# A metaformer layer on one core: normalisation as (x + negative mean) * root with a chain of 13 operations, and the order of product, index and statistics in the odd steps of the second pass

## The chip, the cores and the metric

The kernel runs on one core of a Trainium2 chip. The metric is the time of one execution on the device in microseconds (us); smaller is better. The engines are named as in the profile: PE is TensorE, DVE is VectorE, ACT is ScalarE, POOL is GpSimd, SP is SyncE, which here only issues DMAs. Each engine works through its own instructions in order and waits on semaphores for the others.

## The reference

The input x is (1, 512, 512, 128) in fp32. Two layers of work follow on it.

```
n = (x - mean(x)) / sqrt(var(x) + 1e-6)                # over the 128 channels
a = sigmoid((n @ Wa1 + ba1) * (n @ Wa2 + ba2))          # 16 channels
b = sigmoid((n @ Wb1 + bb1) * (n @ Wb2 + bb2))
z = einsum('bikc,bkjc->bijc', a, b)
x = x + sigmoid(n @ Wg + bg) * ((LN(z) * g2 + b2) @ Wz + bz)

t = x as (512, 512, 128);  m = (t - mean(t)) / sqrt(var(t) + 1e-5)
logits = m @ gate_w.T + gate_b                          # 64 experts
top 8 tokens of each expert over dim 0 of the softmax, an expert MLP on
their pooled rows, its output scattered back and added
x = t + that
```

The second layer has one batch entry of 262144 tokens, so each of the 64 experts picks 8 tokens out of all of them.

## The kernel before

Rows i of x lie on the 128 partitions, 4 blocks of them, and a *group* is 8 columns (GT = 8) of one block: a tile of 128 x 8 x 128. There are 256 groups and two passes over them, then a tail for the chosen tokens.

**First pass** (`body1` of each engine; 16 groups, u = 0 to 15, to a body, the bodies r = 0 and 1 and the last ones written out and those between in a hardware loop on DVE, ACT, POOL and SP; PE's code is written out in full). SP loads a group into one of 8 buffers `x_in`. In step n, DVE takes the statistics of group n with 8 `bn_stats` (L875). For two groups together, in the even step behind them, DVE computes the root and the shift of the normalisation in a chain of small operations on 128 x 16 numbers (`norm_op`, operations 0 to 13: `spread_op` L825 to L830, the mean L842, `root_op` L807 to L820, and L848), one between each two `bn_stats`. Each waits on the semaphore `chain1` for the one before it. The last, operation 13 (L848), stands at the head of the next, odd step; it turns the mean into -mean * root and tells `norm_ready`. POOL waits for that and normalises 7 of the 8 tiles of each of the two groups in place, x * root + shift (L524); DVE does the eighth (L919), three steps behind the statistics. PE transposes the tiles (L1323), ACT copies them out of PSUM (L672), and in the next step PE multiplies them by the weights (L1326). ACT makes the gate g (L663) and copies the 4 x 16 columns for a and b (L667); DVE multiplies these (product, L870, for group n - 7 in step n), and ACT makes the sigmoid of the product (L688) at the end of its step three groups on. ACT's L667 waits for the product of two groups back (`prod` before, two `proj` buffers), and the product waits for L688 of the group before, as `prod` is one buffer. In 4 of 16 groups ACT also copies transposed a out of PSUM (L679), just before L688. SP stores g and a.

**Second pass** (`body2`, 8 steps to a body, written out for the first four bodies and the last of every slab, and in a loop between). DVE gates the first half of a group (L1014, tells `gated_low`), the first two chain operations of the pair come, then the second half (L1022, `gated`). POOL adds x to the first half (L590, tells `y_low`) and the second (L592, `y_ready`). In the steps u = 1 and 5 POOL then does four sums for the layer norm of z (L548, L551, twice), and in u = 3 and 7 it normalises z for four groups to come (L568, L572). PE transposes y, multiplies it by the expert weights, and the logits of 8 tokens by 64 experts come out in PSUM; they are multiplied by the root and put into `logit` by ACT in even steps (L736) and by DVE in odd steps (L1054). PE transposes `logit` into PSUM bank 6, where DVE takes the 8 largest (L1030, `max`) and their places (L1045, `max_index`, tells `cand_done`), and ACT then makes the exponentials in place (L752) and, in odd steps, the square of z (L706). DVE's 8 `bn_stats` of y (L1035) for the second normalisation wait for `y_low` and, from the fifth on, for `y_ready`; the chain's operations stand between them in even steps. In both kinds of step the order on DVE is: gates, `max`, the first `bn_stats` with its wait for `y_low`, `max_index`, in odd steps L1054, the other `bn_stats`.

Of the kernel before, what the change touches and what calls it, by code (L numbers as in the profile page):

```python
# [9 lines left out]
ALU = mybir.AluOpType  # L10
# [8 lines left out]
K = 8  # L19
# [12 lines left out]
GT = 8  # L32
# [6 lines left out]
NX1 = 8  # L39
NX = 4  # L40

CH1 = 13
CH2 = 12
CH3 = 12

# [7 lines left out]
def build(nc, x, Wa1, ba1, Wa2, ba2, Wb1, bb1, Wb2, bb2, ln2_g, ln2_b, Wg, bg, Wz, bz,  # L53
# [32 lines left out]
    with ctx:  # L86
# [29 lines left out]
        x_in = carve(NX1, GT, CZ)  # L116
# [7 lines left out]
        tmp1 = carve(4, 2 * GT)  # L124
# [202 lines left out]
        def valid(n, end=NG):  # L327

            return not isinstance(n, int) or 0 <= n < end
# [167 lines left out]
        def _(pool):  # L497
# [17 lines left out]
            def body1(r):  # L515
                for u in range(U1):
                    n = r * U1 + u
                    if not valid(n):
                        continue
                    s, par, i = u % NX1, u // 2 % 2, u % 2 * GT  # L520
                    pool.wait_ge(norm_ready, r * (U1 // 2) + u // 2 + 1)
                    pool.sem_inc(pool_gate, 1)
                    for t in range(GT - 1):
                        norm = G.tensor_scalar(x_in[:, s, t], x_in[:, s, t], norm1[:, par, 0, i + t:i + t + 1],  # L524
                                               norm1[:, par, 1, i + t:i + t + 1], ALU.mult, ALU.add)
                        if t == HT - 1:
                            norm.then_inc(xn_low, 1)
                    norm.then_inc(xn_high, 1)
# [250 lines left out]
        def _(dve):  # L779
# [53 lines left out]
            def norm_op(i, par, base):  # L833

                st, y, mean = st1[:, par], norm1[:, par, 0], norm1[:, par, 1]
                if i > 1:
                    dve.wait_ge(chain1, base + i)
                    dve.sem_inc(dve_gate, 1)
                if i < 3:
                    spread_op(i, st, tmp1, EPS_C, 2).then_inc(chain1, 1)  # L840
                elif i == 3:
                    V.scalar_tensor_tensor(mean, tmp1[:, 0], 0.5, st[:, :, 4], ALU.mult, ALU.add).then_inc(chain1, 1)  # L842
                elif i == 4:
                    spread_op(3, st, tmp1, EPS_C, 2).then_inc(chain1, 1)
                elif i < 13:
                    root_op(i - 5, tmp1[:, 1], y, tmp1[:, 3], tmp1[:, 2]).then_inc(chain1, 1)
                else:
                    V.scalar_tensor_tensor(mean, mean, -1.0, y, ALU.mult, ALU.mult).then_inc(norm_ready, 1)  # L848

            def body1(r):  # L850
                for u in range(U1):
# [8 lines left out]
                    def chain(*ops):  # L860
                        if chains:
                            for i in ops:
                                norm_op(i, par, base)
# [15 lines left out]
                    if chains and even:  # L879
                        dve.wait_ge(bn_done, 2 * b + 2)  # L880
                        since(dve, xn_high, 2 * b - 2)
                        since(dve, xn_own, 2 * b - 2)
                        dve.sem_inc(dve_gate, 1)
                        chain(0, 1)
                    else:
                        chain(13)
                    if valid(n):
                        dve.wait_ge(x_loaded[u % NX1], (r * (U1 // NX1) + u // NX1 + 1) * 16)
                    stats(0)
# [27 lines left out]
                    if valid(m):  # L917
                        dve.wait_ge(norm_ready, (r * (U1 // 2) + v // 2) + 1)
                        V.tensor_scalar(x_in[:, v % NX1, GT - 1], x_in[:, v % NX1, GT - 1],  # L919
                                        norm1[:, v // 2 % 2, 0, v % 2 * GT + GT - 1:v % 2 * GT + GT],  # L920
                                        norm1[:, v // 2 % 2, 1, v % 2 * GT + GT - 1:v % 2 * GT + GT],
                                        ALU.mult, ALU.add).then_inc(xn_own, 1)
                    if even:
                        chain(12)

# [57 lines left out]
            def body2(r, h, rr):  # L983
                for u in range(U2):
# [51 lines left out]
                            if t == GT - 1:  # L1036
                                last.then_inc(ybn_done, 1)

                    if bn:
                        dve.wait_ge(y_low, n + 1)  # L1040
                    stats(0)
                    if valid(m):
                        dve.wait_ge(max_done, m + 1)
                        dve.sem_inc(dve_gate, 1)
                        V.max_index(out=place[:, b, s], in_max=cand[:, b, s, 0:K], in_values=psum[:, 6, :]).then_inc(cand_done, 1)  # L1045
                    k, w = n - 3, (u - 3) % U2
                    if u % 2 == 1 and valid(k):
                        dve.wait_ge(l_psum, k + 1)
                        since(dve, lt_psum, k)
                        dve.sem_inc(dve_gate, 1)  # L1050
                        dve.wait_ge(chain2, (r * (U2 // 2) + (u - 3) // 2 + 1) * CH2)
                        dve.sem_inc(dve_gate, 1)
                        root = yroot[:, w // 2 % 2, w % 2 * GT:(w % 2 + 1) * GT]
                        V.tensor_tensor(logit, psum[:, 4 + w % 2, :].rearrange("p (t e) -> p t e", e=E),  # L1054
                                        root.unsqueeze(2).to_broadcast([P, GT, E]), ALU.mult).then_inc(logit_ready, 1)
                    if u == 2:
                        finish(0)
                    if u == 3:
# [454 lines left out]
```

## Time and profile before

| | us |
|---|---|
| median of 3 runs | 2846.76 |
| the 3 runs | 2839.78, 2846.76, 2856.62 |
| the profiled execution | 2845.97 |
| its span, first to last instruction | 2844.3 |
| first pass, first to last transpose of PE (L1323) | 25.6 to 1054.8 |
| second pass, first to last gate of DVE (L1014) | 1143.3 to 2697.4 |

The page gives as busy: PE 2492.0 us (88% of the span), DVE 2419.6 (85%), POOL 1833.7 (64%), ACT 1600.7 (56%). The mean granted TensorE clock is 0.951. Times are microseconds from the span's start unless marked ns. Operations of DVE and ACT overlap at their ends, so the next can start before the shown end of the one in front; idle time counts only where nothing runs.

### The profile page before, as it was taken

The numbers are of one execution on the slowest core, as the hardware profiler recorded it, in microseconds if no ns is written. First come the engines' busy times: TensorE is split into PE (matmuls) and PEld (weight loads), VectorE is DVE, ScalarE is ACT, GpSimd is POOL, SyncE is SP. The second block draws the span as 40 slices with busy tenths as digits, with TensorE's granted clock in tenths as the row PEclk, the third lists the DMA queues.
The fourth block names the chain that finished last, engine by engine and source line by source line (L and its number), as shares of the span: only waits on it lengthen the run. The fifth ranks groups of instructions, "written<-read, shape, count | busy, mean of one in ns | idle before, by whom it ended". The sixth has DMA issues, their size and how long they took to land. (4 is left out here: it accounts for less than half of the span.)

```text
span 2844.3 us, 74908 instructions
## 1 busy us (share of the span) xinstructions
PE 2492.0 (88%) x16595; PEld 2052.9 (72%) x16595; DVE 2419.6 (85%) x9699; ACT 1600.7 (56%) x4096; POOL 1833.7 (64%) x2714
## 2 busy tenths in 40 slices
PE   6999999999999985999999889999899999988816
PEld 5888888888888874677777667777676777766614
DVE  7999999999989971899999899998898899998941
ACT  4877777877777771454554445544444445444410
POOL 5988888888878863665665566655655656554520
PEclk9999999999999998999999999999999999999958
DMA  6888888888888864788887878878878878889916
GB/s 204 279 281 277 275 279 274 273 273 275 280 280 272 282 226 136 269 296 273 290 289 270 277 270 290 291 267 278 269 274 284 276 271 288 280 323 338 334 32 241
DMA packets 276026, 763.60 MB, mean 268 GB/s; under 512 B 45234, under 2 KB 78452, under 8 KB 275572
## 3 DMA queue, kind: packets, MB, share of 16 engines
q1 hardware_dynamic: 246988, 740.20, 77.1%
q10 hardware_dynamic: 28200, 19.35, 2.3%
q8 instruction: 104, 1.70, 0.2%
q14 instruction: 222, 1.82, 0.2%
q0 software_dynamic: 512, 0.53, 0.1%
HBM read 472.00 MB, written 287.97 MB: 267 GB/s over the span
## 5 line engine op out<-in xcount | busy, mean ns | idle before, releaser
L524 POOL TENSOR_SCALAR arena<-arena 128x128 f32<-128x128 f32 x1792 | 855.4, 492 | 194.2 <-DVE arena L848 194.2
L1326 PE MATMUL psum<-w_all,arena 128*128 128x192 f32 x4096 | 921.8, 330 | 0.1
L590 POOL TENSOR_TENSOR arena<-arena 128x512 f32<-128x512 f32 x256 | 326.1, 1274 | 571.0 <-DVE arena L1014 381.4
L1326 PEld LDWEIGHTS psum<-w_all,arena 128*128 128x128 f32 x4096 | 636.8, 196 | 40.8 <-ACT arena L672 0.3
L1323 PE MATMUL psum<-ident,arena 128*128 128x128 f32 x2048 | 573.0, 280 | 67.9 <-ACT arena L672 41.7
L1035 DVE BATCH_NORM_STATS2 arena<-arena 128x6 f32<-128x128 f32 x2048 | 518.3, 283 | 67.7 <-POOL arena L590 65.2
L743 ACT ACTIVATE arena<-psum 128x1024 f32<-128x1024 f32 x256 | 267.0, 1043 | 441.7 <-PE psum L1407 432.3
L875 DVE BATCH_NORM_STATS2 arena<-arena 128x6 f32<-128x128 f32 x2048 | 508.0, 279 | 5.7 <-issue 3.8
L1407 PE MATMUL psum<-w_exp,arena 128*128 128x64 f32 x4096 | 494.1, 275 | 0.0
L1407 PEld LDWEIGHTS psum<-w_exp,arena 128*128 128x128 f32 x4096 | 487.1, 195 | 0.0
L1368 PE MATMUL psum<-arena 64*128 64x512 f32 x1024 | 304.7, 673 | 113.7 <-DVE arena L1022 111.5
L663 ACT ACTIVATE arena<-psum 128x512 f32<-128x512 f32 x512 | 306.6, 599 | 137.7 <-PE psum L1326 129.2
L1323 PEld LDWEIGHTS psum<-ident,arena 128*128 128x128 f32 x2048 | 290.9, 142 | 123.4 <-issue 79.9
L1392 PEld LDWEIGHTS psum<-ident,arena 128*128 128x128 f32 x2048 | 241.2, 146 | 129.2 <-POOL arena L590 39.5
L592 POOL TENSOR_TENSOR arena<-arena 128x512 f32<-128x512 f32 x256 | 324.4, 1267 | 0.0
L1392 PE MATMUL psum<-ident,arena 128*128 128x128 f32 x2048 | 297.7, 286 | 29.7 <-ACT arena L743 14.2
L672 ACT ACTIVATE arena<-psum 128x512 f32<-128x512 f32 x512 | 308.2, 602 | 10.2 <-PE psum L1323 10.2
L1355 PEld LDWEIGHTS psum<-b_flat,arena 128*128 128x128 f32 x1024 | 196.0, 201 | 148.6 <-issue 110.3
L1355 PE MATMUL psum<-b_flat,arena 128*128 (+1 forms) x1024 | 270.5, 411 | 32.4 <-DMA arena<-aT_dram 28.9
L752 ACT ACTIVATE psum<-psum,arena 128x512 f32<-128x512 f32 x256 | 169.5, 662 | 187.2 <-DVE arena L1045 177.1
L736 ACT ACTIVATE arena<-psum,arena 128x64 f32<-128x64 f32 x1024 | 223.7, 329 | 66.8 <-issue 25.3
L667 ACT ACTIVATE arena<-psum 128x256 f32<-128x256 f32 x512 | 197.0, 385 | 75.0 <-DVE arena L870 68.4
(187 smaller groups left out, 3239.3 us busy)
## 6 DMA issues: line engine op xcount, KB each, us to landing
arena<-in_x_dram SPq DMA_DIRECT2D x512, 512.0 KB, 5.1
gate_dram<-arena SPq DMA_DIRECT2D x256, 512.0 KB, 5.8
arena<-gate_dram SPq DMA_DIRECT2D x256, 512.0 KB, 5.7
out_dram<-arena SPq DMA_DIRECT2D x256, 512.0 KB, 3.2
arena<-aT_dram SPq DMA_DIRECT2D x128, 256.0 KB, 5.3
aT_dram<-arena SPq DMA_DIRECT2D x64, 256.0 KB, 2.8
b_flat<-in_L_ffn_weight_dram ACTq DMA_DIRECT2D x64, 256.0 KB, 5.6
b_flat<-in_L_ffn_weight_dram SPq DMA_DIRECT2D x32, 512.0 KB, 11.5
```

Source lines behind the costliest of these rows:

```text
L524: norm = G.tensor_scalar(x_in[:, s, t], x_in[:, s, t], norm1[:, par, 0, i + t:i + t + 1], norm1[:, par, 1, i + t:i + t + 1], ALU.mult, ALU ...
L590: G.tensor_tensor(yg[:, s, 0:HT], yg[:, s, 0:HT], xg[:, s, 0:HT], ALU.add).then_inc(y_low, 1)
L592: G.tensor_tensor(yg[:, s, HT:GT], yg[:, s, HT:GT], xg[:, s, HT:GT], ALU.add).then_inc(y_ready, 1)
L663: A.activation(g_out[:, v % 4, half * HT:(half + 1) * HT].rearrange("p (b t) c -> p b t c", b=2), banks[:, :, :, 4 * C:], ACT.Sigmoid).the ...
L672: A.activation(xT1[:, half], psum[:, half, :], ACT.Copy, bias=1.0).then_inc(xt_ready, 1)
L875: last = V.bn_stats(st1[:, u // 2 % 2, u % 2 * GT + t], x_in[:, u % NX1, t])
L1035: last = V.bn_stats(st2[:, u // 2 % 2, u % 2 * GT + t], yg[:, u % NX, t])
L1323: xt = PE.transpose(psum[:, half, t * P:(t + 1) * P], x_in[:, u % NX1, half * HT + t], ident[:, :])
L1326: pr = PE.matmul(psum[:, 2 + 2 * half + t // 2, at:at + 4 * C + CZ], xT1[:, half, t * P:(t + 1) * P], w_all[:, :], start=True, stop=True)
L1355: last = PE.matmul(psum[:, bank, 0:SLAB], at_in[:, slot, k], ba_all[:, k, c, z_cols(slab)], start=(k == 0), stop=(k == KB - 1))
L1392: last = PE.transpose(psum[:, 2 + t // HT, t % HT * P:(t % HT + 1) * P], yg[:, v % NX, t], ident[:, :])
L1407: last = PE.matmul(psum[:, 4 + v % 2, t * E:(t + 1) * E], yT[:, t * P:(t + 1) * P], w_exp[:, :], start=True, stop=True)
```

## The change

The mean is computed with its sign turned (L842) and stays as it is; POOL and DVE normalise as (x + negative mean) * root. Operation 13 goes; operation 12 (the last of the root, at the end of the even step) tells `norm_ready`, and `chain1` counts 12 to a pair. In the odd steps of the second pass L1054 now comes first, then `max_index`, then the first `bn_stats` with its wait for `y_low`. The even steps keep their order.

```
-CH1 = 13
+CH1 = 12
@@ POOL, body1
-                        norm = G.tensor_scalar(x_in[:, s, t], x_in[:, s, t], norm1[:, par, 0, i + t:i + t + 1],
-                                               norm1[:, par, 1, i + t:i + t + 1], ALU.mult, ALU.add)
+                        norm = G.tensor_scalar(x_in[:, s, t], x_in[:, s, t], norm1[:, par, 1, i + t:i + t + 1],
+                                               norm1[:, par, 0, i + t:i + t + 1], ALU.add, ALU.mult)
@@ DVE, norm_op
                 elif i == 3:
-                    V.scalar_tensor_tensor(mean, tmp1[:, 0], 0.5, st[:, :, 4], ALU.mult, ALU.add).then_inc(chain1, 1)
+                    V.scalar_tensor_tensor(mean, tmp1[:, 0], -0.5, st[:, :, 4], ALU.mult, ALU.subtract).then_inc(chain1, 1)
...
-                elif i < 13:
-                    root_op(i - 5, tmp1[:, 1], y, tmp1[:, 3], tmp1[:, 2]).then_inc(chain1, 1)
                 else:
-                    V.scalar_tensor_tensor(mean, mean, -1.0, y, ALU.mult, ALU.mult).then_inc(norm_ready, 1)
+                    root_op(i - 5, tmp1[:, 1], y, tmp1[:, 3], tmp1[:, 2]).then_inc(chain1 if i < 12 else norm_ready, 1)
@@ DVE, body1
                         chain(0, 1)
-                    else:
-                        chain(13)
...
                         V.tensor_scalar(x_in[:, v % NX1, GT - 1], x_in[:, v % NX1, GT - 1],
+                                        norm1[:, v // 2 % 2, 1, v % 2 * GT + GT - 1:v % 2 * GT + GT],
                                         norm1[:, v // 2 % 2, 0, v % 2 * GT + GT - 1:v % 2 * GT + GT],
-                                        norm1[:, v // 2 % 2, 1, v % 2 * GT + GT - 1:v % 2 * GT + GT],
-                                        ALU.mult, ALU.add).then_inc(xn_own, 1)
+                                        ALU.add, ALU.mult).then_inc(xn_own, 1)
@@ DVE, body2
-                    if bn:
+                    if bn and u % 2 == 0:
                         dve.wait_ge(y_low, n + 1)
-                    stats(0)
-                    if valid(m):
-                        dve.wait_ge(max_done, m + 1)
-                        dve.sem_inc(dve_gate, 1)
-                        V.max_index(out=place[:, b, s], in_max=cand[:, b, s, 0:K], in_values=psum[:, 6, :]).then_inc(cand_done, 1)
+                    if u % 2 == 0:
+                        stats(0)
                     k, w = n - 3, (u - 3) % U2
                     if u % 2 == 1 and valid(k):
...
                         V.tensor_tensor(logit, psum[:, 4 + w % 2, :].rearrange("p (t e) -> p t e", e=E),
                                         root.unsqueeze(2).to_broadcast([P, GT, E]), ALU.mult).then_inc(logit_ready, 1)
+                    if valid(m):
+                        dve.wait_ge(max_done, m + 1)
+                        dve.sem_inc(dve_gate, 1)
+                        V.max_index(out=place[:, b, s], in_max=cand[:, b, s, 0:K], in_values=psum[:, 6, :]).then_inc(cand_done, 1)
+                    if bn and u % 2 == 1:
+                        dve.wait_ge(y_low, n + 1)
+                    if u % 2 == 1:
+                        stats(0)
```

## Rows read from the trace of the kernel before

**Rows 1.** Busy by stretch: us, PE, PEld, DVE, ACT, POOL, clock, DMA share, GB/s.
```profile
25.00:1060.00 1035.00, 976.96 (x6384) 878.04 (x6384) 933.93 (x4306) 815.82 (x1851) 854.06 (x1789) 0.99 0.84 272
1143.00:2703.00 1560.00, 1409.56 (x9273) 1097.82 (x9272) 1420.89 (x5163) 761.53 (x2187) 924.83 (x850) 0.96 0.83 287
```

**Rows 2.** Waits, whole span: who waited for whom, us, times, longest us.
```profile
POOL arena L590 <- DVE arena L1014: 381.4, 98, 6.8
POOL arena L524 <- DVE arena L848: 194.2, 128, 21.0
POOL arena L590 <- issue: 189.3, 55, 5.5
...
ACT arena L667 <- DVE arena L870: 68.4, 136, 3.0
DVE arena L1035 <- POOL arena L590: 65.2, 180, 1.1
...
DVE arena L825 <- issue: 17.0, 7, 2.7
...
DVE arena L870 <- ACT b_flat L688: 15.1, 13, 3.0
...
DVE arena L825 <- POOL arena L524: 11.5, 6, 2.1
```

**Rows 3.** DVE's timeline (start, us) at the chain's end; then L848 by its source line.
```profile
601.14 0.17 DVE L820 SCALAR_TENSOR_TENSOR arena<-arena 128x16 f32<-128x16 f32 x1
601.45 0.17 DVE L848 SCALAR_TENSOR_TENSOR arena<-arena 128x16 f32<-128x16 f32 x1
601.54 0.86 DVE L875 BATCH_NORM_STATS2 arena<-arena 128x6 f32<-128x128 f32 x4
...
L848 DVE SCALAR_TENSOR_TENSOR arena<-arena x128: 174/175/178, 23.3 to 1045.3; 128x16 f32<-128x16 f32 x128
```

**Rows 4.** POOL's timeline, the 14 tiles of one pair, in brackets its idle time.
```profile
633.04 6.72 POOL L524 TENSOR_SCALAR arena<-arena 128x128 f32<-128x128 f32 x14 [0.89 <-DVE arena L848]
```

**Rows 5.** Timeline of all engines, first pass: from one product to the next.
```profile
500.05 0.63 DVE L870 TENSOR_TENSOR arena<-arena 128x256 f32<-128x256 f32 x1
...
500.71 0.38 ACT L667 ACTIVATE arena<-psum 128x256 f32<-128x256 f32 x1
...
503.37 0.44 ACT L688 ACTIVATE b_flat<-arena 128x256 f32 x1
...
503.94 0.64 DVE L870 TENSOR_TENSOR arena<-arena 128x256 f32<-128x256 f32 x1
```

**Rows 6.** DVE's timeline, second pass: an odd step and the head of an even one.
```profile
1802.32 0.69 DVE L1014 TENSOR_TENSOR arena<-psum,arena 128x512 f32<-128x512 f32 x1
...
1803.61 0.69 DVE L1030 MAX8 arena<-psum 128x8 f32<-128x512 f32 x1
1804.50 0.29 DVE L1035 BATCH_NORM_STATS2 arena<-arena 128x6 f32<-128x128 f32 x1 [0.20 <-POOL arena L590]
...
1805.38 0.67 DVE L1054 TENSOR_TENSOR arena<-psum,arena 128x512 f32<-128x512 f32 x1
...
1807.33 0.67 DVE L1014 TENSOR_TENSOR arena<-psum,arena 128x512 f32<-128x512 f32 x1
...
1810.09 0.29 DVE L1035 BATCH_NORM_STATS2 arena<-arena 128x6 f32<-128x128 f32 x1 [0.65 <-POOL arena L590]
```

**Rows 7.** POOL's timeline, the same odd step and the head of the even one.
```profile
1803.19 1.27 POOL L590 TENSOR_TENSOR arena<-arena 128x512 f32<-128x512 f32 x1 [4.00 <-DVE arena L1014]
...
1808.04 0.78 POOL L551 TENSOR_TENSOR arena<-arena 128x256 f32<-128x256 f32 x1
1808.78 1.27 POOL L590 TENSOR_TENSOR arena<-arena 128x512 f32<-128x512 f32 x1
```

**Rows 8.** Groups by line: POOL on z, busy us, mean ns of one, idle before.
```profile
L568 POOL TENSOR_TENSOR arena<-b_flat,arena 128x512 f32 (+1 forms) x64 | 82.2, 1284 | 34.0 <-DVE arena L820 34.0
L572 POOL TENSOR_TENSOR arena<-arena 128x512 f32<-128x512 f32 x64 | 67.7, 1058 | 15.1 <-POOL arena L568 15.1
```

## Prediction

> **What bounds the kernel now.** Averages over two passes say little, so I began with the busy time by stretch: the first pass runs from 25 to 1060 us (PE busy 977 of 1035 us, DVE 934, POOL 854), the second from 1143 to 2703 us (DVE 1421 of 1560, PE 1410, POOL 925) [rows 1]. Then I asked who waits for whom [rows 2], and then looked at single pairs of groups in the timelines [rows 3 to 7].
>
> *First pass.* POOL waits 194 us for L848 of DVE, the last operation of the root chain, once in each of the 128 pairs, and for nothing else [rows 2]. So POOL is never the bound here: a pair takes it 6.7 us, and the pairs come every 8.05 us on average ((1045.3 - 23.3) / 127, first and last start of L848) [rows 3, 4]. DVE has no long waits: 28.5 us at 13 loop edges (L825, put down to "issue" and to POOL), 15.1 us of L870 on ACT's L688 [rows 2]. With 934 of 1035 us busy, DVE sets the pace of POOL, POOL that of PE. But two others are close. PE has only 58 us idle in the stretch. And there is a ring between DVE and ACT: the product L870 releases ACT's L667 (ACT waits 68.4 us for it, 136 times), and ACT, after several operations in its fixed order, does L688, for which the next product waits [rows 2, 5].
>
> *Second pass.* DVE is the engine with the most work, but the chain that repeats goes through POOL. In an odd step the gate L1014 of DVE releases POOL's L590; then POOL does L592, in two of the four odd steps four sums (L548, L551) and in the other two the normalisation of z, and only then L590 of the even step. DVE's statistics of the even step wait for that. The rows show it: POOL's L590 of the odd step starts at 1803.19, the last of the sums ends at 1808.82, L590 of the even step starts at 1808.78 with no idle time before it and ends at 1810.05, and DVE starts its statistics at 1810.09 after 0.65 us of idling [rows 6, 7]. POOL's L590 waited 98 + 55 = 153 times of 256 [rows 2]. All 128 odd steps are among these (they follow a pause of some 4 us each, the row at 1803.19 is one), so in only 25 even steps POOL was idle and in 103 it came straight from other work.
>
> **The change, part by part.**
>
> *1. L848 and its wait go.* The chain has 13 operations for 14. L820 starts at 601.14, L848 at 601.45, the next statistics at 601.54: 0.40 us from L820 to the statistics. Behind the changed kernel's last chain operation stand the same statistics, and they follow an operation of that size without a wait by 0.09 us (L848 to L875) [rows 3]. Saved on DVE: 0.40 - 0.09 = 0.31 us for a pair, 128 x 0.31 = 40 us if DVE alone sets the pace. POOL's pause shrinks by as much, from 0.89 to about 0.58 us in a plain pair [rows 4], and is still there to be waited out, so POOL does not become the bound.
>
> norm_ready comes earlier by the same 0.31 us, as L820 ends at 601.31 and L848 at 601.62 [rows 3]. That alone gives POOL and PE nothing beyond DVE's own pace, but behind a loop edge, where everyone waits for the chain, it passes through fully.
>
> What is late next is the ring with ACT. In the rows the product starts at 500.05, ACT's L667 starts as it ends (500.71), L688 ends at 503.81, the next product starts at 503.94: 3.89 us from product to product, with L679 and four other operations of ACT between L667 and L688 and no idle time shown before any [rows 5]. The removed time lies just between these two products, so where the ring is closed like this, DVE reaches the product 0.31 us earlier and waits there. L679 is done in 4 of 16 groups, so in 4 of 8 pairs. The other four pairs have no L679 in the ring, and get the whole 0.31. In the pairs with L679 the value lies between 0 and 0.31; I take 0.1, since the ring is ACT's work and PE's together and some of PE's own lateness there came from POOL. Sum: 64 x 0.31 + 64 x 0.1 = 19.8 + 6.4 = 26 us. Bounds: 15 us if the pair behind each of the 16 turns of the loop doesn't gain either (48 x 0.31), 40 us if the ring gives way everywhere; PE's 58 us of idle time lie above both.
>
> *2. (x + negative mean) * root on POOL and on DVE.* The number of operations, tiles and operands is as before; L842 writes the negative mean by another constant and a subtraction. On DVE the streams are of the same length: 0. On POOL the trace has no add-then-multiply of this form. Nearest rows: with equal element counts L568 (a subtraction) takes 1284 ns and L572 (a multiplication) 1058 ns, 21% apart [rows 8]. So between -21% and +21% of some 480 ns (6.72 / 14, [rows 4]), -100 to +100 ns an operation. Anything cheaper, and up to about 40 ns dearer (0.58 / 14), is hidden in POOL's pause. I take 0, as the tensor operand and the two column operands are the same.
>
> *3. Odd steps of the second pass: product of the logits, index, statistics.* Before, DVE did max L1030, then waited for y_low with statistics L1035 at its head (1804.50, 0.20 us of idling behind the max that ends at 1804.30), then the index, then L1054 (1805.38) [rows 6]. Now L1054 follows the max at once. Its own waits have long been met, since max_done, l_psum and the chain are older than this step's max. Operations that follow without a wait start before the shown end of the one in front (L848 ends at 601.62, L875 starts at 601.54: 0.08 us [rows 3]), so each odd step loses 0.20 + 0.08 = 0.28 us; y_low is there when the statistics come, about a microsecond later than now. The index comes 0.1 us later, and behind it the exponential, then the square on ACT, which POOL's sums want. POOL's last sum starts at 1808.04 [rows 7], 2.7 us after the index of that step ended (about 1805.4, where L1054 starts [rows 6]), and only these two operations of ACT lie between, so 0.1 us finds room. 128 x 0.28 = 36 us for DVE.
>
> But in 103 of the even steps that follow, DVE's statistics wait for POOL's L590, and POOL's work from the odd gate on is as long as before (gate end 1803.01, y_low 1810.05) [rows 6, 7]. DVE comes to the even step 0.28 us earlier and idles 0.28 us longer. Only the 25 even steps with an idle POOL keep it: 25 x 0.28 = 7 us. Bounds: 0 and 36 us. I take 7.
>
> A rule that speaks against this discount: the Trainium skill, Perfetto Trace Analysis, section Identifying Performance Opportunities, has it that one improves the most-contended engine, to be found by its occupancy. By that DVE, at 1421 of 1560 us, would be the one, and the 36 us would come out. The waits of the trace say otherwise, so this stands below as a rival.
>
> *Sum.* 26 + 7 = 33 us off the profiled execution's 2846.0 us (span 2844.3, so 1.7 us lie around it) gives 2813. The median of the runs shown, 2846.8, is 0.8 above the profiled one: 2814 us.
>
> **The rivals.**
>
> *A. DVE is the bound in the first pass without the ring's help.* For it: DVE's idle time on L688 is but 15 us in all. Against: 0.13 us from the end of L688 to the product is what a wait just met looks like [rows 5]. 40 + 7 = 47 us: 2799.
>
> *B. The first pass is held by ACT and PE.* For it: PE is busy for 94% of it [rows 1], and ACT's 136 waits for the product show how tight that ring is. Then DVE's saving turns into waits at L870 nearly everywhere, and only the loop edges and the second pass give something: about 8 us, 2839.
>
> *C. Occupancy decides in both passes.* 40 + 36 = 76 us: 2771. Against: 0.65 us of idling at L1035 in the even step, with no idle time of POOL before its L590 [rows 6, 7].
>
> *D. Slower: add-then-multiply costs POOL more.* Price +21%, 100 ns for each of the 14 operations of a pair: POOL needs 6.7 + 1.4 = 8.1 us for it, and with 28.5 / 128 = 0.2 us for the loop edges 8.3 against 8.05 now: 128 x 0.25 = 32 us slower, less the 7 of the second pass: 2871. It decides from about 75 ns more an operation ((8.05 - 0.2 - 6.7) / 14 = 82, less the release time). For it speaks only L568 against L572, whose access patterns also differ.
>
> *E. The change does not do what it says:* the odd step waits at L1054 or the index instead. Then the second pass gives 0 and the sum is 26: 2820, inside the forecast's own range.
>
> **How the numbers follow.** Forecast 45% (with E; own range 2805 to 2826), A 22% (2795 to 2805), B 21% (2826 to 2843), C 5%, D 7%. About 0.5%, or 14 us, is what a measurement of this kernel can tell from no change. Faster by more than that, below 2832.5: 45 + 22 + 5 and a third of B, 0.78; within it 0.15; slower 0.07. For 8 in 10 the range takes in the forecast, most of A and B: 2796 to 2841.
>
> **What would show it.** L848 is gone and POOL's wait, now for L820, is near 194 - 128 x 0.31 = 154 us or more. L870's waits for L688 grow from 15 us to 25 or more; if they don't, A is right, and if they reach 40, B. A start-to-start distance of L524's first operations of a pair near 7.85 us on average, and 14 operations of L524 that still take 6.7 us (D otherwise). In the second pass the time between the gates of an odd step and the next even one falls from 5.0 us (1802.32 to 1807.33 [rows 6]) to 4.7, the wait of L1035 for L590 vanishes there and grows by about 0.28 us in the even steps, so that its sum stays near 65 us or rises; the pass is 7 us shorter. The prediction is wrong if the second pass gives 20 us or more, or the first under 15 or over 40.

## The result, and the profile after

The changed kernel takes 2830.9 us (median of 8 runs, 2821.6 to 2835.4) against 2848.7 us before (8 runs, 2839.8 to 2856.6): ratio 0.9939, interval 0.9921 to 0.9956, so 17.8 us less. Measured a second time (12 runs against 17) it had 2833.8 against 2846.6 us, ratio 0.9958 (0.9945 to 0.9971), 12 us less by the ratio. The forecast of 2814 lies 17 us too low, the time itself within the range.

That is where agreement ends. The profiled execution is 10.8 us shorter in span (2844.3 to 2833.5), and what it shows by stretch is not what I had predicted. Measured between events that both kernels have (first transposes to last ones on PE, and first to last gate of DVE):

| | before | after | after, second measurement | predicted change |
|---|---|---|---|---|
| first pass, us | 1029.2 | 1029.5 | 1024.7 | -26 |
| second pass, us | 1554.2 | 1543.7 | 1549.4 | -7 |

The first pass gave 0 (of 26), 4.5 in the second measurement, the second about 5 to 10 (of 7). Seven profiles of this case have the changed first pass with nothing else changed in it: 1024.7 to 1030.9 us, 1027.8 on average. Two have the old one: 1029.2 and 1026.9. The granted clock is no part of it: 0.98 and 0.96 in the two stretches, where it was 0.99 and 0.96 [rows 1].

The same windows as in [rows 1], after the change (the second one 13 us shorter):

```profile
25.00:1060.00 1035.00, 971.05 (x6384) 879.03 (x6384) 907.90 (x4178) 813.27 (x1851) 852.71 (x1789) 0.98 0.85 272
1143.00:2690.00 1547.00, 1401.50 (x9261) 1095.95 (x9262) 1432.74 (x5155) 759.11 (x2185) 923.10 (x850) 0.96 0.84 289
```

In the first pass DVE does 26 us less work (933.9 to 907.9) with 128 instructions fewer (x4306 to x4178), and the stretch holds the same number of PE's matmuls (x6384): the work went, the time stayed. In the second DVE's busy time even grew (1420.9 to 1432.7) in a shorter window. That is waiting which the profile counts as work, and comes up again below.

Who waits for whom (us, times, longest), beside [rows 2]:

```profile
POOL arena L590 <- DVE arena L1010: 377.8, 96, 6.0
POOL arena L524 <- DVE arena L820: 195.1, 128, 20.8
POOL arena L590 <- issue: 186.7, 54, 5.5
...
ACT arena L667 <- DVE arena L868: 74.8, 114, 3.6
PE psum L1324 <- ACT arena L672: 57.2, 59, 3.5
...
DVE arena L868 <- issue: 46.3, 96, 2.8
DVE arena L1031 <- POOL arena L590: 43.3, 59, 1.2
...
DVE arena L825 <- issue: 29.4, 12, 3.4
DVE arena L868 <- ACT b_flat L688: 22.0, 22, 3.0
```

L868 is the product (L870 before), L820 the last operation of the chain (L848 before), L1010 the gate (L1014), L1031 the statistics of the second pass (L1035). Three rows carry the result. POOL's wait for the chain, which was to fall by 40 us, stands at 195.1 as before (194.2). The product's waits are 46.3 + 22.0 = 68 us at 118 of its 256 executions, where they were 15.1 + 6.8 = 22 us at 22. And L1031 waits for L590 only 59 times for 180.

POOL's normalisation, before and then after:

```profile
L524 POOL TENSOR_SCALAR arena<-arena 128x128 f32<-128x128 f32 x1792 | 855.4, 492 | 194.2 <-DVE arena L848 194.2
```

```profile
L524 POOL TENSOR_SCALAR arena<-arena 128x128 f32<-128x128 f32 x1792 | 854.3, 491 | 195.1 <-DVE arena L820 195.1
```

The chain's end and the next product on DVE, beside [rows 3] and [rows 5] (start, us):

```profile
500.88 0.16 DVE L820 SCALAR_TENSOR_TENSOR arena<-arena 128x16 f32<-128x16 f32 x1
500.96 0.86 DVE L873 BATCH_NORM_STATS2 arena<-arena 128x6 f32<-128x128 f32 x4
502.33 0.70 DVE L868 TENSOR_TENSOR arena<-arena 128x256 f32<-128x256 f32 x1 [0.51 <-issue]
```

and ACT in the same place:

```profile
500.54 0.38 ACT L667 ACTIVATE arena<-psum 128x256 f32<-128x256 f32 x1
500.80 0.61 ACT L672 ACTIVATE arena<-psum 128x512 f32<-128x512 f32 x1
501.28 0.62 ACT L679 ACTIVATE arena<-psum 128x512 f32<-128x512 f32 x1
501.76 0.44 ACT L688 ACTIVATE b_flat<-arena 128x256 f32 x1
```

The statistics start 0.08 us after L820, as predicted: the 0.31 us is gone. Then DVE idles 0.51 us before the product. The profile puts that down to "issue", but L688 ends at 502.20 and the product starts at 502.33: the same 0.13 us behind L688 as in [rows 5]. So "issue" hides the wait for ACT here, and a reader who adds up only the row that names L688 sees 22 us. But not all of the 68 us are that wait. 90 of the 118 products start 0.13 us behind the end of an L688, with 58.5 us of idle time in front of them (before the change 22 products, 21.9 us). The other 28 have 9.8 us, and are of another kind. One of them:

```profile
497.57 0.43 ACT L688 ACTIVATE b_flat<-arena 128x256 f32 x1
497.89 0.28 DVE L809 TENSOR_SCALAR arena<-arena 128x16 int32<-128x16 int32 x1
498.51 0.63 DVE L868 TENSOR_TENSOR arena<-arena 128x256 f32<-128x256 f32 x1 [0.35 <-issue]
```

L688 ended at 498.00, half a microsecond before, and the product starts 0.35 us behind the end of DVE's own L809. This pause stands at two places of the 16 groups of a turn, in 14 turns, in the changed kernel and in the one with the shorter chain alone, and nowhere in the kernel before. Its cause is not known. The 9.8 us stand against the 40 that the shorter chain saves.

### The profile page after: what moved, and what is told of

The parts are those of the page before. It is cut to its first block and busy times, and to the rows that moved or that the text cites. A ratio compares the mean times of both kernels' runs of the same rounds, so it can differ in the third digit from the quotient of the medians.

```text
span 2833.5 us, 74540 instructions
## 1 busy us (share of the span) xinstructions
PE 2480.2 (88%) x16595; PEld 2053.9 (72%) x16595; DVE 2407.2 (85%) x9571; ACT 1596.3 (56%) x4096; POOL 1831.4 (65%) x2714
## 5 line engine op out<-in xcount | busy, mean ns | idle before, releaser
L524 POOL TENSOR_SCALAR arena<-arena 128x128 f32<-128x128 f32 x1792 | 854.3, 491 | 195.1 <-DVE arena L820 195.1
L590 POOL TENSOR_TENSOR arena<-arena 128x512 f32<-128x512 f32 x256 | 326.6, 1276 | 564.6 <-DVE arena L1010 377.8
L1031 DVE BATCH_NORM_STATS2 arena<-arena 128x6 f32<-128x128 f32 x2048 | 505.0, 282 | 45.7 <-POOL arena L590 43.3
L873 DVE BATCH_NORM_STATS2 arena<-arena 128x6 f32<-128x128 f32 x2048 | 506.6, 278 | 0.4 <-issue 0.3
L663 ACT ACTIVATE arena<-psum 128x512 f32<-128x512 f32 x512 | 306.5, 599 | 138.6 <-PE psum L1327 128.0
L592 POOL TENSOR_TENSOR arena<-arena 128x512 f32<-128x512 f32 x256 | 324.2, 1266 | 0.0
L672 ACT ACTIVATE arena<-psum 128x512 f32<-128x512 f32 x512 | 309.7, 605 | 9.8 <-PE psum L1324 9.8
L667 ACT ACTIVATE arena<-psum 128x256 f32<-128x256 f32 x512 | 196.9, 385 | 77.0 <-DVE arena L868 74.8
```

Of the source, the lines that this page charges most:

```text
L590: G.tensor_tensor(yg[:, s, 0:HT], yg[:, s, 0:HT], xg[:, s, 0:HT], ALU.add).then_inc(y_low, 1)
L592: G.tensor_tensor(yg[:, s, HT:GT], yg[:, s, HT:GT], xg[:, s, HT:GT], ALU.add).then_inc(y_ready, 1)
L663: A.activation(g_out[:, v % 4, half * HT:(half + 1) * HT].rearrange("p (b t) c -> p b t c", b=2), banks[:, :, :, 4 * C:], ACT.Sigmoid).the ...
L672: A.activation(xT1[:, half], psum[:, half, :], ACT.Copy, bias=1.0).then_inc(xt_ready, 1)
L873: last = V.bn_stats(st1[:, u // 2 % 2, u % 2 * GT + t], x_in[:, u % NX1, t])
L1031: last = V.bn_stats(st2[:, u // 2 % 2, u % 2 * GT + t], yg[:, u % NX, t])
```

## The experiments

Each ratio is to runs of the kernel before made beside it. Gates and passes are measured as in the table above.

**The two parts alone.** The first kernel has the shorter chain and add-then-multiply, with the old order of the second pass; the other has the new order with the old chain.

```
first: body2 as before                 second: CH1 = 13, chain, L524, L919 as before
```

> The first pass's part alone (chain of 13, (x + negative mean) * root), the second pass in the order of before. Theory R (the ring of the product, ACT's L667 to L688 and the next product sets the pace of the first pass): 0 us against before, within 3, the first pass stays at 1029 us from the first to the last transpose, DVE's waits at the product near 65 us against 22. Rival (DVE sets the pace and the one profile of the changed kernel was an unlucky one): 15 to 26 us faster.

> The second pass's part alone (product of the logits, index, statistics in odd steps), the first pass of before. Theory P (POOL's chain from the odd gate to y_low of the even step sets the pace; only even steps with an idle POOL gain): 7 to 11 us faster than before, odd steps 0.29 us shorter, even steps 0.29 us longer. Rival (the two parts help each other, or the gain of 18 us of the whole comes from somewhere else): under 5 us or over 15.

Chain alone: 2843.0 against 2844.6 us, ratio 0.9996 (0.9985 to 1.0006); first pass 1030.9 us. Order alone: 2834.8, ratio 0.9966 (0.9955 to 0.9978), 9.7 us less; second pass 1545.5 us. So the whole gain that can be told from nothing is the order's. The parts together make -11 us by their ratios, the whole -18 (-22 to -13) when first measured and -12 (-16 to -8) the second time: the second agrees with the sum, and no effect of the one part on the other is needed. Why the first measurement showed some 5 us more stays open.

**Is the ring closed in every pair?** The ring is the round from the product on DVE through ACT's L667 to L688, which sets the product's one buffer free for the next product. Here the product has two buffers: DVE may write the product of group v + 1 while ACT has not yet done L688 of group v. (Their room comes from 1 KB less of scratch memory for POOL's DMAs, in both kernels.) Once on the changed kernel, once on the one before.

```
-        prod = carve(2 * C, GT)
+        prods = [carve(2 * C, GT) for _ in range(2)]
...                                    (L688 and the product use prods[v % 2])
-                            since(dve, ab_ready, m)
+                            since(dve, ab_ready, m - 1)
```

> The changed kernel with two buffers for the product in place of one, so that a product no longer waits for ACT's sigmoid of the group before but for the one before that (the buffer comes from 1 KB less of scratch memory for GpSimd's DMAs). Theory R: the ring is open, the 68 us of DVE's waits at the product fall under 15 us, and the first pass shortens by 25 to 45 us, until DVE (7.3 us for a pair and the loop turns) or PE (64 us idle) is the bound. Rival (the first pass is held by PE and ACT together, or by the turns of the loops, and the product only waits for what is late anyway): under 8 us.

> The kernel before with two buffers for the product. Together with the same edit on the changed kernel it shows what the shorter chain is worth where the ring is open. Theory R: pairs of groups take 7.6 us for 7.28 with the shorter chain, so this is 30 to 40 us slower than the changed kernel with two buffers for the chain, plus 10 for the second pass: 2825 to 2837. Rival (two buffers make DVE's chain free in both): within 15 us of the changed kernel with two buffers.

| product buffers | chain of 14 | chain of 13 |
|---|---|---|
| one | 2845, pass 1029.2 | 2831, pass 1029.5 |
| two | 2826.2, ratio 0.9929 (0.9908 to 0.995), pass 1009.6 | 2785.1, ratio 0.9786 (0.9769 to 0.9802), pass 981.0 |

(the right column has the new order of the second pass too). With one buffer the shorter chain is worth 0 us of the first pass. With two it is worth 28.6 us of it, and the second buffer alone is worth 20 on the old chain and 48 on the new (44 by the second measurement of the changed kernel). That is the proof that the 0.31 us was saved and then waited for at the product. Nor was the pass held by the busy time of ACT or PE, whose work is the same in all four. The 48 us are above the 25 to 45 that were expected, the 24 us of waits above the 15. The product's waits in the changed kernel with two buffers, by its source line:

```profile
  ACT b_flat L688: 16.7, 20
  issue: 6.0, 24
  ACT arena L667: 1.1, 3
```

24 us for 68, and 14 for 58.5 of those that start 0.13 us behind L688; the rest are short pauses of the other kind, here in other groups (9.9 us). And POOL's tiles of two pairs, in the changed kernel with one buffer:

```profile
501.24 6.75 POOL L524 TENSOR_SCALAR arena<-arena 128x128 f32<-128x128 f32 x14 [0.57 <-DVE arena L820]
509.21 6.70 POOL L524 TENSOR_SCALAR arena<-arena 128x128 f32<-128x128 f32 x14 [1.22 <-DVE arena L820]
```

The pause of the first pair is the 0.57 us that I had forecast (0.58); that of the next is 1.22: what one pair gained came back behind another. Over the eight pairs of one turn of the loop (medians over the turns 2 to 14, from one chain's first operation to the next one's, us):

```
before         8.41  7.96  7.60  7.81  7.67  8.04   9.96  7.71
after          8.63  7.30  7.58  7.41  8.06  7.76  10.48  7.68
two buffers    7.24  7.28  7.35  7.28  7.35  7.28  11.37  6.67
```

Pairs 1, 3 and 5 gained 1.3 us together, pairs 0, 4 and 6 lost 1.1 (the seventh column holds the turn of the loop); by means the sum of eight went from 64.9 to 65.1. With two buffers all pairs but those at the turn run at 7.2 to 7.4 us, and the turn pays some of it back.

**Does L679 close the ring?** I had taken the ring as closed only in pairs with ACT's copy L679. The waits for L688 do grow mostly in the four of 16 groups with it, from 1.8 to 29.8 us, and in the twelve others from 20.1 to 28.7. Here L679 is moved behind L688 (same operation, same waits), in the changed kernel and in the one with two buffers.

```
-  (L673 to L680: the copy of at_out)     ahead of L688
+  (the same lines)                       behind it
```

> The changed kernel with ACT's copy L679 behind L688 in place of ahead of it. If the copy is what closes the ring in 4 of 16 groups (the step of the prediction), the waits at the product in these pairs (0.4 to 0.7 us) go down by up to 0.5 us each: 64 x 0.4 = 25 us faster than the changed kernel. If the ring is closed by the whole of ACT's work and PE's halves in it, and L679 only takes its turn, under 10 us.

> Two buffers for the product and L679 behind L688, on the changed kernel. Theory R: with two buffers the ring is open and the place of L679 is worth nothing more: within 4 us of two buffers alone (2785). Rival: the two edits add up, another 7 us.

With one buffer 2827.3 us, ratio 0.9941 (0.9922 to 0.9961): the interval covers the changed kernel's own. The pass is 1022.2 us, 7 less than in the profile of the changed kernel and 2.5 less than when that ran again. The product's waits fall only to 52.7 us: those for L688 go from 29.8 to 2.5 us in the four groups and rise from 28.7 to 40.4 in the others, most of it at the two groups that come next in the turn. With two buffers 2792.4, ratio 0.9804 (0.9787 to 0.9822), no gain. So L679 says where the wait is met and little of how long the turn takes: what is not given back there is given back behind it. What is left of the ring is L663, L667, L672 and L688 in their order, with the matmuls of PE that they wait for; which of them makes L688 late was not tested.

**Does POOL's chain take what the odd steps save?** First by cutting POOL's other work: the sums L548 and L551 on 16 of 256 columns and the normalisation of z on 1 of 16 channels, once with the new order and once with the old one (the rest as in the changed kernel). Both leave out the rest of that part of the computation.

```
-                    G.tensor_tensor(z_sum, z_sum, z[:, par, c, :], ALU.add)
+                    G.tensor_tensor(z_sum[:, 0:16], z_sum[:, 0:16], z[:, par, c, 0:16], ALU.add)
...                                    (L551, L568 and L572 cut likewise)
```

> The changed kernel with POOL's sums on 16 of 256 columns and the normalisation of z on one of 16 channels, all waits kept: POOL's work behind the odd groups is short (part of the computation is left out). Theory P: the waits of the even steps on POOL go and small operations of DVE no longer meet POOL's: even steps of 6.1 to 6.4 us for 6.9 to 7.4, the second pass 60 to 90 us shorter than the changed kernel's. Rival (PE or DVE is the bound): under 20 us.

> The same cut of POOL's work with the second pass in the order of before (the first pass is that of the changed kernel; part of the computation is left out). Theory P: with an idle POOL every odd step's 0.29 us counts, so this is 128 x 0.29 = 37 us slower than the cut with the new order, within 8. Rival (the order is worth 10 us whatever POOL does): 10 us slower.

New order 2765.5 us, ratio 0.9717 (0.9695 to 0.9739); old order 2796.9, ratio 0.9838 (0.9816 to 0.986). The order is worth 31.5 us here and 9.7 with all of POOL's work. The 128 odd steps are 0.29 us shorter in both (4.99 to 4.70 us), which makes 37; what differs is the even steps. With the cut they take 6.49 us whatever the order (6.66 in step 0). With all the work they grow as the odd ones shrink (medians from gate to gate, us, for each of the eight steps of a turn of the loop):

```
                 0     1     2     3     4     5     6     7
before         6.75  4.99  7.09  5.00  6.57  4.99  7.08  5.00
after          7.04  4.70  7.38  4.70  6.87  4.70  7.37  4.71
```

The exchange is the predicted one, 0.29 for 0.29, and it falls where it was predicted: in the kernel with the order alone the median change of the even steps is 0.01 us less for the 24 that found POOL idle before the change, and 0.28 us more for the 102 others (the first and the last step left out). Its place within the step is another. Before the change DVE did, behind the gate of 1807.33 [rows 6]:

```profile
1807.92 0.21 DVE L825 TENSOR_TENSOR arena<-arena 128x16 f32<-128x16 f32 x1
1808.06 0.17 DVE L827 SCALAR_TENSOR_TENSOR arena<-arena 128x16 f32<-128x16 f32 x1
1808.15 0.68 DVE L1022 TENSOR_TENSOR arena<-psum,arena 128x512 f32<-128x512 f32 x1
```

After the change, the head of an even step from its gate on:

```profile
1732.29 0.67 DVE L1010 TENSOR_TENSOR arena<-psum,arena 128x512 f32<-128x512 f32 x1
1732.88 0.50 DVE L825 TENSOR_TENSOR arena<-arena 128x16 f32<-128x16 f32 x1
1733.31 0.17 DVE L827 SCALAR_TENSOR_TENSOR arena<-arena 128x16 f32<-128x16 f32 x1
1733.40 0.68 DVE L1018 TENSOR_TENSOR arena<-psum,arena 128x512 f32<-128x512 f32 x1
1734.00 0.69 DVE L1026 MAX8 arena<-psum 128x8 f32<-128x512 f32 x1
1735.33 0.29 DVE L1031 BATCH_NORM_STATS2 arena<-arena 128x6 f32<-128x128 f32 x1 [0.65 <-POOL arena L590]
```

and POOL beside it, after:

```profile
1732.61 0.73 POOL L548 TENSOR_TENSOR arena<-arena,b_flat 128x256 f32<-128x256 f32 x1 [0.29 <-POOL arena L551]
1733.29 0.78 POOL L551 TENSOR_TENSOR arena<-arena 128x256 f32<-128x256 f32 x1
1734.04 1.26 POOL L590 TENSOR_TENSOR arena<-arena 128x512 f32<-128x512 f32 x1
```

The wait before the statistics is 0.65 us in both kernels. L825, a 128x16 operation that takes some 0.2 us, now shows 0.50 and ends at 1733.38, as POOL's L548 does (1733.34). DVE came 0.28 us earlier to L825, found POOL inside L548, and was held there. That is also why DVE's busy time grew in the stretch while its waits fell. The groups by line have it as a mean, before and after (busy us, mean ns, idle before):

```profile
L825 DVE TENSOR_TENSOR arena<-arena 128x16 f32<-128x16 f32 x256 | 66.6, 260 | 29.0 <-issue 17.0 <-POOL arena L524 11.5
```

```profile
L825 DVE TENSOR_TENSOR arena<-arena 128x16 f32<-128x16 f32 x256 | 95.4, 373 | 33.8 <-issue 29.4 <-POOL arena L524 3.3
```

28.8 us more in an operation that the diff does not touch: 26.2 of it in the second pass, most of what the odd steps saved. (The median L825 of the steps 0, 2, 4 and 6 goes from 0.30, 0.21, 0.38 and 0.21 us to 0.58, 0.50, 0.68 and 0.49.) The hold costs nothing by itself here, as DVE still waits 0.65 us for POOL behind it: without it the wait would be the longer. The cut kernels take away POOL's long chain and the hold together, and so do not part the two; the kernel under "Shortening POOL's chain instead" does.

**Is L825 held by POOL's running operation?** The first two operations of the chain, L825 and L827, behind the maximum of the even step instead of in front of it, in the changed kernel. There POOL is always inside L590 or L592.

```
-                        chain(0, 1)        (behind the gate L1010)
+                        chain(0, 1)        (behind the maximum L1022)
```

> The changed kernel with the first two operations of the second pass's chain (L825, L827) behind the max of the even step in place of between the gates. In the changed kernel's trace L825 takes 0.42 to 0.51 us to the next start where 0.14 to 0.23 stood before, with POOL on its last sum. Theory P: POOL's chain to y_low is the bound and this stall costs nothing: within 4 us of the changed kernel. Rival (the gain of the odd steps is lost in this stall): up to 128 x 0.28 = 36 us faster.

2903.0 us, ratio 1.0211 (1.0188 to 1.0234): 69 us more than the changed kernel's 2833.8, measured beside it. I had expected no more than 4 us either way, or a gain. DVE, then POOL, in an even step:

```profile
1758.29 1.22 DVE L825 TENSOR_TENSOR arena<-arena 128x16 f32<-128x16 f32 x1
1759.42 1.30 DVE L827 SCALAR_TENSOR_TENSOR arena<-arena 128x16 f32<-128x16 f32 x1
1760.65 0.28 DVE L1031 BATCH_NORM_STATS2 arena<-arena 128x6 f32<-128x128 f32 x1
```

```profile
1758.19 1.27 POOL L590 TENSOR_TENSOR arena<-arena 128x512 f32<-128x512 f32 x1
1759.41 1.26 POOL L592 TENSOR_TENSOR arena<-arena 128x512 f32<-128x512 f32 x1
```

Each of the two small operations ends 0.05 us behind POOL's operation beside it (1759.51 and 1759.46, 1760.72 and 1760.67): 1.22 and 1.30 us for what takes 0.17 to 0.2. The Trainium skill, SBUF — State Buffer, section Who interferes with whom, says that a DVE instruction with two SBUF inputs contends with a GpSimd instruction that reads SBUF, for a pair of ports that is an exclusive lock. The traces agree, with these two rows as the price.

**Then can POOL's order be mended?** One pair of sums is moved from each of the odd steps 1 and 5 to the even step before it, and the normalisation of z from 3 and 7 to 2 and 6 (where it can't be the first batch), behind L592. POOL is then idle at the even gate.

```
-                    for back in (3, 1) if u % ZB == 1 else ():
+                    for back in (1,) if u % ZB == 1 else (2,) if u % ZB == 0 else ():
...                                    (L568 and L572 in step 2 for 3, but for the first batch)
```

> The changed kernel, with POOL's work behind the odd groups halved: one of the two sums of a z step moves from steps 1 and 5 to steps 0 and 4, and the normalisation of z from steps 3 and 7 to steps 2 and 6 (but for the first batch of a slab). Nothing is added or taken away. Theory P: POOL is idle before every even step's L590, the waits at L1031 in even steps go, and with them 0.93 us in steps 2 and 6 and 0.28 us in steps 0 and 4 of some 28 bodies: up to 65 us faster than the changed kernel, 30 at least if PE (idle 146 us in the pass) takes over. Rival (DVE's own occupancy or PE sets the pace of the second pass, POOL's waits are a symptom): under 10 us.

2880.8 us, ratio 1.0129 (1.0109 to 1.015), some 50 us slower than the changed kernel, where 30 to 65 us faster were expected. POOL's chain was indeed broken: L590 now waits 168 + 73 = 241 times of 256 (before it was 96 + 54), and the statistics wait for it but 10.8 us. The even steps are still longer, 7.38, 7.89, 7.21, 7.89 us. Their middle on DVE shows why:

```profile
1750.73 0.28 DVE L1032 BATCH_NORM_STATS2 arena<-arena 128x6 f32<-128x128 f32 x1
1750.96 1.08 DVE L831 SCALAR_TENSOR_TENSOR arena<-arena 128x16 f32<-128x16 f32 x1
1751.96 0.28 DVE L1032 BATCH_NORM_STATS2 arena<-arena 128x6 f32<-128x128 f32 x1
1752.19 0.17 DVE L808 TENSOR_SCALAR arena<-arena 128x16 int32<-128x16 int32 x1
...
1752.69 0.68 DVE L810 TENSOR_SCALAR arena<-arena 128x16 int32<-128x16 int32 x1
```

and POOL:

```profile
1750.74 1.27 POOL L568 TENSOR_TENSOR arena<-b_flat,arena 128x512 f32 x1
1752.28 1.06 POOL L572 TENSOR_TENSOR arena<-arena 128x512 f32<-128x512 f32 x1 [0.27 <-POOL arena L568]
```

L831 (L830 in the changed kernel) ends at 1752.04 with L568, L810 at 1753.37 with L572 (1753.34). The small operations of the chain stand in the even steps, and the long operations of POOL now do too. What the wait gave up, the holds took back with interest; that nothing else did is argued from these rows, not tested.

**Shortening POOL's chain instead.** This is the changed kernel with two product buffers, and a semaphore that lets the second sum start behind the first and not behind the square's sum of the pair before: each L548 and L551 has its own accumulator and has to wait only for the operation two before it. This takes the pause of 0.29 us in front of L548 away (the row at 1732.61 above, and POOL's row at 1807.36 before the change is like it).

```
-                    pool.wait_ge(z_summed, 2 * (zi - slab) - 2)
+                    pool.wait_ge(z_summed, 2 * (zi - slab) - 3)      (ahead of L548)
...
+                    pool.wait_ge(z_summed, 2 * (zi - slab) - 2)      (ahead of L551)
+                    pool.sem_inc(pool_gate, 1)
```

> The changed kernel with two buffers for the product, and with POOL's second sum L548 of a step waiting for the first L548 alone and not for the L551 between, which takes away POOL's pause of 0.29 us among the four sums of steps 1 and 5. No work is added or taken away. Theory P: the pause lies on the chain from the odd gate to y_low of steps 2 and 6, so each of some 55 such steps shortens by 0.29 us: 16 us faster than two buffers alone (2785), 2769, with DVE's and PE's work as before. Rival (0.29 us of POOL's time is hidden by DVE or PE): under 4 us.

2766.6 us against 2845.5, ratio 0.9725 (0.9709 to 0.9741): 79 us faster than before the change, and 18 faster than two buffers alone. POOL from the sums of an odd step to the head of the even one (L553 is L551 in the changed kernel, L592 is L590):

```profile
1670.67 0.73 POOL L548 TENSOR_TENSOR arena<-arena,b_flat 128x256 f32<-128x256 f32 x1
1671.36 0.73 POOL L553 TENSOR_TENSOR arena<-arena 128x256 f32<-128x256 f32 x1
1672.04 0.74 POOL L548 TENSOR_TENSOR arena<-arena,b_flat 128x256 f32<-128x256 f32 x1
1672.73 0.73 POOL L553 TENSOR_TENSOR arena<-arena 128x256 f32<-128x256 f32 x1
1673.41 1.28 POOL L592 TENSOR_TENSOR arena<-arena 128x512 f32<-128x512 f32 x1
```

No pause in front of the second L548: it starts 0.68 us behind the start of the sum before it, where it was 1.02 (1731.59 to 1732.61). Even steps 2 and 6 fall from 7.37 to 6.99 us; steps 0 and 4 stay (7.03, 6.87). The second pass is 1522.9 us for 1546.9. In steps 2 and 6 the hold has not gone, it has passed from L825 (0.18 us now) to the operation behind it, which lasts 0.76 us at 1672.75, and the statistics wait for POOL only 14.2 us in all. So it is the length of POOL's chain that set these steps, and now DVE and POOL are about equally late in them. A pause on an engine that is 60% busy was worth as much as the whole of the change under study, since it stood in the chain that repeats.

**The changed kernel once more.**

> The changed kernel once more, since its two parts alone came to 1 and 10 us and the whole to 18. If the parts simply add up: 0.9955 to 0.9970 of before. If they help each other (for which no trace shows a mechanism): 0.9945 or less.

Ratio 0.9958 (0.9945 to 0.9971), as told at the head.

## Why the prediction was right and where it was wrong

- *Saved on DVE, 0.31 us a pair:* right. The statistics follow L820 by 0.08 us (500.88, 500.96).
- *The ring with ACT gives way in half of the pairs, 26 us:* the step that failed. Measured 0 us (chain alone: 0.9996, and 0.9985 to 1.0006 is -4 to +2 us; the pass itself 1030.9 us for 1029.2). The waits for L688 grew by 36.6 us, and the pauses of unknown cause are another 9.8. I had let each pair keep or lose its own 0.31 us. In fact the four pairs without L679, booked with the whole of it, hand their share on and it is waited off at the next closed place: the four groups with L679 took 28 us more, 0.44 us each, which is more than a pair had saved. Even my lower bound of 15 was too high, and by my own words the prediction of this pass is wrong, under 15. I had seen the right ring and the sign of a wait just met, and then cut its effect by a count of L679, a guess that the rows shown did not bear: moving L679 gave 7 us at most, with the waits passing to other groups, and opening the ring 44 to 48. Neither bound reached down to what rival B gave for this pass.
- *What would tell:* only in part. I had written that waits of the product for L688 that stay under 25 us mean A, and 40 us or more B. The row that names L688 has 22.0 us, and so would have pointed to A. It is 58.5 us, and B, once those booked as "issue" are sorted by when L688 ended. The other two signs were plain: POOL's wait was to fall to some 154 us and stayed at 195, and the chain's first operations (L825) start (1040.3 - 19.1) / 127 = 8.04 us apart, not 7.85.
- *Rival B* was right for the first pass in its size (about 1 us) and in that the saving turns into waits at the product nearly everywhere, and its 2839 is nearer to 2830.9 than the forecast. What holds the pass is the one buffer between DVE and ACT and not, as B has it, the work of ACT and PE: with two buffers the same work is done 48 us sooner. Rival A, with 40 us in this pass, falls by the same 0 us.
- *POOL's and DVE's add-then-multiply, 0:* right. L524 has 491 ns a tile where it had 492 before (854.3 and 855.4 us for the same 1792 tiles); rival D falls.
- *Odd steps 0.28 us shorter, their wait at the statistics gone:* right, 4.99 to 4.70 us.
- *103 of 128 even steps give it back:* right in size. Predicted 7 us, measured 10.5 and 4.8 in the two profiles, 9.7 for the order alone. The cut kernels show that the cover is POOL: without its work the same edit gives 31.5. And the kernel with the shorter chain on POOL shows that it is that chain. Rival C falls, though DVE was busy for 91% and POOL for 59% of the stretch [rows 1]. The rule that I had weighed there is the Trainium skill's, Perfetto Trace Analysis, section Identifying Performance Opportunities: improve the most-contended engine, found by its occupancy. It would have given 36 us here, and the runs don't agree with it.
- *The 0.28 us shows as a longer wait of L1035 in the even step, so that the sum stays near 65 us or rises:* wrong. The sum fell to 43.3, as the odd steps' waits (121 times) went and the even steps' did not grow. The 0.29 us is at L825, as a longer operation. The sum of the even step was right for a reason that I had not seen.

The two terms together were 33 us where 12 to 18 were measured; the first pass's term alone was 26 too high, more than all of that difference. That the time still lies in the range is owed to the range, which took in most of B for the case that the forecast was wrong, and not to the step that gave the 2814.

## What to carry to other kernels

Where two engines hand one buffer to and fro, ask in which share of the rounds the wait is met without slack, and count the waits booked as "issue" too: here DVE, freed by 0.3 us before such a hand-over, gained nothing until there was a second buffer, and then both gains came together (20 us and 0 alone, 48 in all). A work item saved in front of a chain through another engine comes out as a longer wait or a longer operation in the next step, as both did here, so measure the chain's pace from gate to gate and shorten the chain itself. And before moving work of POOL beside small operations of DVE with two operands in SBUF, look what stands beside them.

## What the runs showed of the hardware

- A small DVE operation with two SBUF operands that meets a running two-operand operation of POOL ends with it: 128x16 operations of 0.17 to 0.2 us lasted 0.50, 1.08, 1.22 and 1.30 us. An int32 one with a single operand, L810, did the same beside L572 (0.68 us, ends at 1753.37 with POOL's 1753.34). The profile counts this as busy time, so it is found by comparing an operation's duration with its usual one, and not among the waits.
- POOL's second sum waited 0.29 us behind the operation just in front of it when its semaphore named that one, and 0 when it named the one before: some 18 us of the kernel's time.
- The order of add and multiplication on POOL has no price here: 491 and 492 ns.
- Idle time that the profile puts down to "issue" can be a wait for another engine: 75 of the product's 96 such waits end 0.13 us behind ACT's L688, as in [rows 5], and the other 21 do not.
- At the turn of the hardware loop DVE idles some 2.5 us (29.4 us in 12 waits at L825, up to 3.4), and these pairs got longer, not shorter, as the others got faster (9.96, 10.48, 11.37 us).
